# Pooled attention of the third layer with its two images side by side on the partitions

## The diff under test

The two images get partitions 0 to 63 and 64 to 127 wherever the pooled attention has 64 channels. `q1` and `energy` become column tiles (image 1 in columns 64 to 127 of the array), the products that read `py1` and `e_out` become row tiles (image 1 in rows 64 to 127). `py1` and `e_out` are then each made by one instruction over 128 partitions for both images. The bias row that was a 65th channel of `py1` becomes a separate product of one row into the same bank (`mixed_bias`), issued ahead of `q1`. `narrow` is loaded twice, and scales and biases that are needed on both halves are spread by small products in the preparation and copied to `twice`. The list of `own_points` is cut at 1 and 5 instead of 2 and 6.

```diff
 POINTS = 4
-POINT_ORDER, POINTS_AHEAD = (1, 2, 0, 3), (2, 6)
...
         ffw = sb("ffw", [C, len(DENSE[0]), TAPS, C])
-        narrow = sb("narrow", [C2, KX * C4 + C2])
...
         half_m2 = res[:, 0]
-        py1 = sb("py1", [C2 + 1, B, PX])
-        mix = sb("mix", [C2 + 1, C2 + C4])
+        py1 = sb("py1", [C, PX])
+        mix, mix_row, twice = sb("mix", [C, C2 + C4]), sb("mix_row", [1, C2 + C4]), sb("twice", [C, 3])
         py2_row = sb("py2_row", [KX * C4, B, PX])
         py2 = sb("py2", [KX * C4, B, PH * PW + 4])
         tx = sb("tx", [C, B, 2, TXW])
-        e_out = sb("e_out", [C2, B, EW])
...
 
-            return PB[0:C2, 4 * b + 3, PX:PX + EW]
...
                 sp.dma_start(tiles[name][:, :], dram[name]).then_inc(s, 16)
-            sp.dma_start(narrow[:, :], dram["narrow"]).then_inc(narrow_in, 16)
+            both = dram["narrow"][:, :]
...
             pool.wait_ge(zeroed, 14)
-            pool.memset(py1[C2:C2 + 1], 1.0).then_inc(zeroed, 1)
-            pool.memset(mix[C2:C2 + 1, 0:C2], 0.0).then_inc(zeroed, 1)
-            pool.wait_ge(zeroed, 16)
...
 
-            for b in range(B):
-                act.wait_ge(q1_pe, b + 1)
-                act.activation(py1[0:C2, b], PB[0:C2, 4 * b, 0:PX], ACT.Relu, bias=bn(bn_bias, 3, 0, C2), scale=bn(bn_scale, 3, 0, C2)).then_inc(py1_act, 1)
+            act.wait_ge(mix_dve, 4)
+            act.wait_ge(q1_pe, B)
+            act.activation(py1[:, :], PB[:, 0, 0:PX], ACT.Relu, bias=twice[:, 1:2], scale=twice[:, 0:1]).then_inc(py1_act, 1)
             act.wait_ge(mixed_pe, 2)
...
-            act.wait_ge(energy_pe, 2)
-            act.activation(e_out[:, 1], energy(1), ACT.Identity, bias=col("p1b", 0, C2)).then_inc(eout_act, 1)
...
                 dve.wait_ge(narrow_in, 16)
-                dve.tensor_copy(mix[0:C2, 0:C2], p1).then_inc(mix_dve, 1)
+                dve.tensor_copy(mix[:, 0:C2], p1).then_inc(mix_dve, 1)
                 dve.wait_ge(fold_pe, 1)
-                dve.tensor_tensor(mix[0:C2, C2:C2 + C4], q2[:, 0:C4], PB[0:C2, 3, 0:C4], ALU.mult).then_inc(mix_dve, 1)
-                dve.tensor_copy(mix[C2:C2 + 1, C2:C2 + C4], PB[C2:C2 + 1, 3, 0:C4]).then_inc(mix_dve, 1)
+                dve.tensor_tensor(mix[:, C2:C2 + C4], q2[:, 0:C4], PB[:, 3, 0:C4], ALU.mult).then_inc(mix_dve, 1)
+                dve.tensor_copy(mix_row[:, C2:C2 + C4], PB[0:1, 3, C4:2 * C4]).then_inc(mix_dve, 1)
+                dve.tensor_copy(twice[:, :], PB[:, 3, 2 * C4:2 * C4 + 3]).then_inc(mix_dve, 1)
...
             dve.wait_ge(energy_pe, 1)
-            dve.tensor_scalar(e_out[:, 0], energy(0), col("p1b", 0, C2), None, ALU.add).then_inc(eout_dve, 1)
+            dve.tensor_scalar(e_out[:, :], PB[:, 5, PX:PX + EW], twice[:, 2:3], None, ALU.add).then_inc(eout_dve, 1)
...
-            mm(PB[0:C2, 3, 0:C4], bn(bn_scale, 4, 0, C4).to_broadcast([C4, C2]), ident[0:C4, 0:C4], start=True, stop=True, tile_position=(0, 0))
-            mm(PB[C2:C2 + P1, 3, 0:C4], bn(bn_bias, 4, 0, C4).to_broadcast([C4, P1]), ident[0:C4, 0:C4], start=True, stop=True, tile_position=(0, C2),
-               skip_group_check=True).then_inc(fold_pe, 1)
+            mm(PB[:, 3, 0:C4], bn(bn_scale, 4, 0, C4).to_broadcast([C4, C]), ident[0:C4, 0:C4], start=True, stop=True, tile_position=(0, 0))
+            mm(PB[0:P1, 3, C4:2 * C4], bn(bn_bias, 4, 0, C4).to_broadcast([C4, P1]), ident[0:C4, 0:C4], start=True, stop=True, tile_position=(0, 0), skip_group_check=True)
+            for b in range(B):
+                to = PB[C2 * b:C2 * b + C2, 3, 2 * C4:2 * C4 + 3]
+                mm(to[:, 0:2], ident[0:C2, 0:C2], small[0:C2, 15:22:6], start=True, stop=True, tile_position=(0, C2 * b), skip_group_check=True)
+                ins = mm(to[:, 2:3], ident[0:C2, 0:C2], col("p1b", 0, C2), start=True, stop=True, tile_position=(0, C2 * b), skip_group_check=True)
+            ins.then_inc(fold_pe, 1)
...
-            pe.wait_ge(zeroed, 16)
-            pe.wait_ge(mix_dve, 3)
+            pe.wait_ge(zeroed, 15)
+            pe.wait_ge(mix_dve, 4)
...
+            def mixed_bias(b):
+
+                for h in range(2):
+                    mm(mixed(b)[:, h], one[0:1].to_broadcast([1, C]), mix_row[:, :], start=h == 0, stop=False, skip_group_check=True)
+
+            mixed_bias(1)
+            pe.wait_ge(sum3_dve, B)
+            mixed_bias(0)
             for b in range(B):
                 pe.wait_ge(x4_act, b + 1)
-                mm(PB[0:C2, 4 * b, 0:PX], q1, x4[:, b], start=True, stop=True).then_inc(q1_pe, 1)
+                mm(PB[C2 * b:C2 * b + C2, 0, 0:PX], q1, x4[:, b], start=True, stop=True, tile_position=(0, C2 * b), skip_group_check=True).then_inc(q1_pe, 1)
             for b in range(B):
                 for h in range(2):
                     ins = pe.transpose(PB[:, 4 * b + 1, C * h:C * h + C], x4[:, b, C * h:C * h + C], ident)
                 ins.then_inc(turn_pe, 1)
-            for b in range(B):
-                pe.wait_ge(py1_act, b + 1)
-                for h in range(2):
-                    ins = mm(mixed(b)[:, h], py1[:, b, C * h:C * h + C], mix[:, :], start=True, stop=True, skip_group_check=True)
-                ins.then_inc(mixed_pe, 1)
-            for b in range(B):
-                mm(PB[0:KX * C4, 4 * b, PX:2 * PX], q2, py1[0:C2, b], start=True, stop=True).then_inc(q2_pe, 1)
-            for b in range(B):
-                pe.wait_ge(tx_dve, b + 1)
-                pe.wait_ge(mixed_dve if b == 0 else mixed_act, 2)
-                for h in range(2):
-                    ins = mm(energy(b), tx[:, b, h, 0:C2], tx[:, b, h, C2:TXW], start=h == 0, stop=h == 1)
-                ins.then_inc(energy_pe, 1)
+            pe.wait_ge(py1_act, 1)
+            for h in range(2):
+                for b in range(B):
+                    at = C2 * b
+                    ins = mm(mixed(b)[:, h], py1[at:at + C2, C * h:C * h + C], mix[at:at + C2, :], start=False, stop=True, tile_position=(at, 0), skip_group_check=True)
+                    if h == 1:
+                        ins.then_inc(mixed_pe, 1)
+            for b in range(B):
+                at = C2 * b
+                mm(PB[0:KX * C4, 4 * b, PX:2 * PX], q2[at:at + C2, :], py1[at:at + C2, :], start=True, stop=True, tile_position=(at, 0), skip_group_check=True).then_inc(q2_pe, 1)
+            pe.wait_ge(tx_dve, B)
+            pe.wait_ge(mixed_dve, 2)
+            pe.wait_ge(mixed_act, 2)
+            for h in range(2):
+                for b in range(B):
+                    ins = mm(energy(b), tx[:, b, h, 0:C2], tx[:, b, h, C2:TXW], start=h == 0, stop=h == 1, tile_position=(0, C2 * b), skip_group_check=True)
+            ins.then_inc(energy_pe, 1)
             own_points(range(0, POINTS_AHEAD[0]))
-            for b in range(B):
-                pe.wait_ge(eout_dve if b == 0 else eout_act, 1)
-                mm(fine(b), e_out[:, b, 0:C], e_out[:, b, C:EW], start=True, stop=True).then_inc(fine_pe, 1)
+            pe.wait_ge(eout_dve, 1)
+            for b in range(B):
+                at = C2 * b
+                mm(fine(b), e_out[at:at + C2, 0:C], e_out[at:at + C2, C:EW], start=True, stop=True, tile_position=(at, 0), skip_group_check=True).then_inc(fine_pe, 1)
             own_points(range(*POINTS_AHEAD))
             for b in range(B):
                 pe.wait_ge(attn_dve, b + 1)

```

More of the change, by code:

```diff
@@ L60 @@
 POINTS = 4
-POINT_ORDER, POINTS_AHEAD = (1, 2, 0, 3), (2, 6)
+POINT_ORDER, POINTS_AHEAD = (1, 2, 0, 3), (1, 5)
 LN_EPS, BN_EPS, NORM_MIN, SUM_MIN = 8e-8, 1e-5, 1e-12, 1e-35
@@ L138, in build @@
         ffw = sb("ffw", [C, len(DENSE[0]), TAPS, C])
-        narrow = sb("narrow", [C2, KX * C4 + C2])
+        narrow = sb("narrow", [C, KX * C4 + C2])
         q2, p1 = narrow[:, 0:KX * C4], narrow[:, KX * C4:KX * C4 + C2]
@@ L213, in build @@
         tx = sb("tx", [C, B, 2, TXW])
-        e_out = sb("e_out", [C2, B, EW])
+        e_out = sb("e_out", [C, EW])
         low, esum, erec = sb("low", [C, B]), sb("esum", [C, B]), sb("erec", [C, B])
@@ L255, in build @@
         unit_dve, unit_act, used_dve, used_act = (sem(n) for n in ("unit_dve", "unit_act", "used_dve", "used_act"))
-        q1_pe, py1_act, fold_pe, mix_dve, q2_pe, py2_act, turn_pe, tx_dve, mixed_pe, mixed_dve, mixed_act, energy_pe, eout_dve, eout_act, fine_pe, low_dve, exp2_act, \
+        q1_pe, py1_act, fold_pe, mix_dve, q2_pe, py2_act, turn_pe, tx_dve, mixed_pe, mixed_dve, mixed_act, energy_pe, eout_dve, fine_pe, low_dve, exp2_act, \
             attn_dve, gw_pe, gw_act, fus_pe, x5_dve = (sem(n) for n in (
                 "q1_pe", "py1_act", "fold_pe", "mix_dve", "q2_pe", "py2_act", "turn_pe", "tx_dve", "mixed_pe", "mixed_dve", "mixed_act", "energy_pe", "eout_dve",
-                "eout_act", "fine_pe", "low_dve", "exp2_act", "attn_dve", "gw_pe", "gw_act", "fus_pe", "x5_dve"))
+                "fine_pe", "low_dve", "exp2_act", "attn_dve", "gw_pe", "gw_act", "fus_pe", "x5_dve"))
```

(22 more changed lines are left out.)

## What the kernel has to compute

```python
def _L2_conv_ref(x, ...):                                    # C = 128, C2 = 64, C4 = 32
    py1 = relu(_bn(_conv1x1(x, q1_w, q1_b), bn1...))         # 64 channels
    py2 = relu(_bn(_conv1x1(py1, q2_w, q2_b), bn2...))       # 32 channels
    pq1, pk1 = py1.reshape(B, C2, -1), x.reshape(B, C, -1)
    e1 = einsum('bcn,bdn->bcd', pq1, pk1)
    e1 = (einsum('oc,bcd->bod', p1_w, e1) + p1_b[None, :, None]).transpose(0, 2, 1)
    pq2 = py2.reshape(B, C4, -1)
    e2 = einsum('bcn,bdn->bcd', pq2, py1.reshape(B, C2, -1)).transpose(0, 2, 1)
    e2 = einsum('oc,bcd->bod', p1_w, e2) + p1_b[None, :, None]
    energy = einsum('bce,bed->bcd', e1, e2)
    attention = softmax(max(energy, axis=-1, keepdims=True) - energy, axis=-1)
    out = gamma[0] * einsum('bcd,bdn->bcn', attention, pq2) + x
    return relu(_bn(conv3x3(out, fus_w) + fus_b, bn3...))
```

## The kernel as it stood

| | before |
| --- | --- |
| time, median of 3 runs | 162.28 us (161.95 to 162.46) |
| profiled execution, its own time | 162.21 us |
| span of its slowest core | 160.4 us (all cores 159.7 to 160.4) |
| granted TensorE clock, all cores | 0.989 to 1.000 |
| TensorE matmul busy | 151.9 us (95%) in 1317 instructions |
| VectorE busy | 124.7 us (78%) |
| ScalarE busy | 97.5 us (61%) |
| GpSimd busy | 24.7 us (15%) |
| chain that ended last | TensorE 81%, VectorE 13%, ScalarE 2%, issue 2% |

### One profiled run, no edit

One profiled execution on the slowest core, in us unless ns is written; L12 is line 12 of the kernel. 1 busy time (PEld: TensorE's weight loads), 2 busy tenths in 40 slices (PEclk: granted clock), 3 DMA queues, 4 the chain that ended last, 5 costly groups with the idle time before them and its releaser, 6 DMA issues.

```text
span 160.4 us, 3342 instructions; the slowest of 8 cores (159.7 to 160.4 us)
## 1 busy us (share of the span) xinstructions
PE 151.9 (95%) x1317; PEld 96.4 (60%) x1317; DVE 124.7 (78%) x314; ACT 97.5 (61%) x218; POOL 24.7 (15%) x50
## 2 busy tenths in 40 slices
PE   6988999899999999999999999999999996999993
PEld 2676665466897887654655443455555453768772
DVE  1796688999689999664699993799999996243782
ACT  3887559733252353452499992799999994440280
POOL 6296060940000031000000000000000004510000
PEclk9999999999999999999999999999999999999999
DMA  3712894000000000000000000000000000000001
GB/s 101 234 59 66 208 270 166 2 4 0 4 0 4 0 0 0 0 0 4 0 2 4 0 0 0 0 4 2 0 0 4 0 0 2 4 2 0 0 0 65
DMA packets 2357, 4.86 MB, mean 30 GB/s; under 512 B 483, under 2 KB 1317, under 8 KB 2341
## 3 DMA queue, kind: packets, MB, share of 16 engines
q1 hardware_dynamic: 2063, 4.37, 9.4%
q10 hardware_dynamic: 278, 0.27, 0.5%
HBM read 4.32 MB, written 0.32 MB: 29 GB/s over the span
## 4 chain that ended last, share of the span: by engine, by line
PE 81%; DVE 13%; ACT 2%; issue 2%; POOL 0%; POOLq 0%
PE PB L1277 19%; PE PB L1267 15%; PE PB L1243 9%; PE PB L1045 4%; PE PB L1404 4%; DVE x L728 3%; DVE prob L843 2%; PE PB L1255 2%; PE PB L1309 2%; PE PB L1107 2%; PE PB L1445 2%; PE PB L1069 1%; PE PB L1237 1%; ACT prob L534 1%; PE PB L1453 1%
## 5 line engine op out<-in xcount | busy, mean ns | idle before, releaser
L925 DVE TENSOR_SCALAR prob<-t,adder_pack 128x512 f32<-128x512 f32 (+1 forms) x86 | 33.0, 470 | 0.1
L1277 PE MATMUL PB<-products,adder_pack 128*32 128x512 f32 x104 | 30.5, 603 | 0.4 <-ACT products L626 0.4
L1277 PE MATMUL PB<-prob,adder_pack 128*32 128x512 f32 x152 | 30.6, 597 | 0.0
L626 ACT ACTIVATE products<-PB,n3a 128x512 f32<-128x512 f32 x52 | 30.2, 885 | 0.5 <-DVE t L971 0.5
L1267 PE MATMUL PB<-prob,adder_pack 128*32 128x512 f32 (+1 forms) x110 | 20.8, 561 | 0.0
L1267 PE MATMUL PB<-products,adder_pack 128*32 128x512 f32 (+1 forms) x66 | 19.5, 555 | 0.0
L925 DVE TENSOR_SCALAR prob<-t2p,adder_pack 128x512 f32<-128x512 f32 x45 | 17.9, 488 | 0.1
L626 ACT ACTIVATE products<-t2p,n2a 128x512 f32<-128x512 f32 x27 | 16.8, 722 | 1.5 <-issue 1.5
L1243 PE MATMUL PB<-x2p,ffw 128*128 128x256 f32 x72 | 17.4, 382 | 0.0
L1277 PEld LDWEIGHTS PB<-prob,adder_pack 128*32 128x32 f32 x152 | 13.1, 108 | 5.8 <-DVE prob L925 1.8
L1243 PEld LDWEIGHTS PB<-x2p,ffw 128*128 128x128 f32 x72 | 13.1, 189 | 1.7
(11 more groups left out here) (279 smaller groups left out, 265.6 us busy)
## 6 DMA issues: line engine op xcount, KB each, us to landing
ffw<-in_dw SPq DMA_DIRECT2D x2, 576.0 KB, 6.8
late_pack<-in_late SPq DMA_DIRECT2D x1, 864.0 KB, 9.8
adder_pack<-in_adder SPq DMA_DIRECT2D x1, 407.5 KB, 8.2
attn_pack<-in_attn SPq DMA_DIRECT2D x1, 386.0 KB, 6.0
ffn_pack<-in_ffn SPq DMA_DIRECT2D x1, 320.0 KB, 3.0
depth_pack<-in_depth SPq DMA_DIRECT2D x1, 274.0 KB, 7.1
x_raw<-in_x SPq DMA_DIRECT2D x2, 128.0 KB, 2.8
pos_rows<-postab SPq DMA_DIRECT2D x1, 256.0 KB, 3.4
```

The lines of the kernel that those rows point to most:

```text
L626: act.activation(slot[:, 0:PX] if len(src.shape) == 2 else slot, src, ACT.Abs, bias=bias, scale=0.5).then_inc(unit_act, 1)
L925: dve.tensor_scalar(slot[:, 0:PX] if len(src.shape) == 2 and src.shape[-1] == PX else slot, src, w, None, ALU.max).then_inc(unit_dve, 1)
L1277: ins = mm(PB[P1 * j:P1 * j + P1, 3], sel32[:, P1 - 1 - u % P1:2 * P1 - 1 - u % P1], slot, start=False, stop=False, tile_position=(0, P1 * ...
```

## Forecast, written ahead of the run

TensorE was taken to set the time where the change acts; 1.5 us back in the attention against 0.6 us for the preparation gave 0.9 us less, 161.4 us, between 160.6 and 162.3 us.

## Measured

About level: a run takes 0.26% more time than it did.

The changed kernel takes 162.9 us (median of 8 runs, 162.59 to 163.06), the kernel before 162.4 us beside it (8 runs, 161.95 to 162.52): ratio 1.0026, interval 1.0014 to 1.0038. It is 0.3% slower. The profiled execution took 162.86 us; its slowest core spans 161.1 us, TensorE's matmuls are busy 153.4 us (95%).

What follows compares the result with a forecast made beforehand.

Steps and rivals of the forecast that it cites:

- Products of two images overlap in the array: In the attention, four products on half the array for two images run side by side: 1.7 us less.
- The gain of the attention: On the attention's path, 1.5 us back, of the 1.7 us less put on its four products.
- The preparation: In the preparation, four more small products, eight TensorE instructions, start second-layer work later: 0.6 us lost.
- The sum: Whole kernel: 1.5 us back in the attention against 0.6 us for the preparation, 0.9 us less, 161.4 us.
- The rival that I named: Attention: row tiles don't overlap, only energy gains 0.5 us, preparation costs 0.9 us; 162.7 us, no separate chance given.

## Review

### Why the prediction was wrong

I forecast 161.4 us, faster; measured were 162.9 us against 162.4 us. The main cause of the outcome: TensorE's granted clock falls to 1.2 GHz for some 3.4 us in the attention, which lengthens a core from about 159.3 us to between 160.8 and 161.3 us, and the slowest core is the time. In each of the 8 executions the slowest core had a low mean clock and such a span; where the clock fell was seen in the one execution that was profiled, on one core. With the eight small bias instructions ahead of the first products made to use all 128 rows of the array in place of one, and nothing else in the attention changed, the kernel took 161.71 us, 0.5% less than the kernel before (interval 0.3 to 0.6%), and no core was that long.

Point by point:

- **Products of two images overlap in the array: right.** I had forecast that four products of the attention (on `py1` with `mix` and with `q2`, then `energy` and `fine`) would take 0.5, 0.5, 0.7 and 0.3 us in place of 0.87, 1.03, 1.23 and 0.56. On a core at full clock the first takes 0.74 us, the third 0.76 and the fourth 0.34; the second is off the chain, four instructions of 256 columns in 0.60 us from the first start to the last end. The Trainium skill, "TensorE: Matmul & The Clock Gate", section "Part 3: Packing small matmuls — row/col tiling", says that matmuls in different row or column tiles run concurrently in the same array. This case's trace agrees, for halves of the array: 8 instructions of 160 columns took 0.76 us where the same 8 had taken 1.23 us.
- **The gain of the attention, forecast as 1.5 us: too large by 0.4 us.** From the start of the sums to the end of the last of the four products a full-clock core needed 7.56 us before (133.18 to 140.74) and needs 5.97 after (133.12 to 139.09), with one 0.48 us piece of the convolution fewer in between, which comes later: 7.56 - 5.97 - 0.48 = 1.11 us. The first product accounts for 0.24 us of the shortfall (0.74 us for 0.5). What I had left out is the second group of bias products, which waits for the sums and stands ahead of q1: q1 starts 1.5 us after the sums begin for 1.2 us before. As q1 itself is 0.4 us shorter, the first of the four products starts only 0.13 us later than before, 2.94 us after the sums begin for 2.81.
- **The preparation, forecast as a loss of 0.6 us: right in kind, 0.43 us in the trace,** and 0.3 us at the end with the kernel before and this preparation alone (160.5 for 160.2 us on full-clock cores).
- **The sum, 0.9 us less: met by a core at full clock, in part by luck.** The two terms as measured give 1.11 - 0.43 = 0.7 us; both were forecast too large, and the misses partly cancel. The median span of such cores is 159.3 us against 160.2 us of the kernel before, and the 0.2 us between 0.7 and 0.9 are not explained. The step that failed is the one from there to the time: I argued on the chain of one core with a clock that stays up, and gave the clock no term. In its place the runs showed, in every execution, a core with a lower mean clock 1.5 us or more above the median of the others, by which the 0.9 us less became 0.5 us more. I did not ask what the shorter, emptier stream of TensorE would do to the clock, on the core where it does most harm.
- **The rival that I named** (row tiles of the two images don't overlap, 162.7 us) comes near the time and for the wrong reason: they overlap. The products with `q2`, in row tiles, took 0.60 us from the first start to the last end for four instructions of 256 columns, where they had taken 1.10 us in turn.

What goes with the fall: between the end of the adder block and the first product on `py1`, TensorE of the kernel before waited 1.23 us and then did the two q1 products one after the other in 1.05 us. In the changed kernel the wait holds eight instructions that use one row of the array, it is 0.35 us longer, and q1 of the two images takes 0.65 us side by side. Shown is that with the eight instructions on all rows, at the same durations, no core with a low clock was 0.9 us or more above the others' median (0 of 32 core executions for 17 of 64), that two dummy products in the wait for the sums nearly did the same (3 of 80, and one of these three was seen to fall in the adder block), and that two placed later did not (10 of 64). Those counts say how long a core was and not where its clock fell; in the traces, one core of eight fell in the attention in the changed kernel, one with the two later dummies, and none in the other six kernels that were traced. Not shown is how much of the fall is due to the q1 products lying side by side and how much to the later start; neither was tried by itself.

The trace's busy share did not show the danger. Over 133.5 to 136.4 us, just before the clock fell on the core hit, TensorE was busy 2.49 of 2.90 us; in the kernel before, over 133.0 to 136.4 us on core 0, 2.17 of 3.40 us, and the clock stayed up. Even core 5 of the changed kernel, whose clock stayed up, was busy for 2.54 of the same 2.90 us, hardly more than the core that lost it. The Trainium skill, "TensorE: Matmul & The Clock Gate", section "HAM oscillation — how this bites in real kernels", puts falls of the clock in the middle of a kernel down to TensorE being idle between bursts. By idle time alone the changed kernel, with the shorter idle stretches there, should have done no worse than the kernel before; the measurements say otherwise, and they decide: here the clock fell with no idle stretch over 0.4 us in the 3 us before, and did not fall with one of 1.23 us.

### What to carry to other kernels

When a change makes TensorE's products narrower, shorter or fewer near a wait, the granted clock is a term of the sum, and the busy share does not tell it: look at the rows and columns of each shape. On a program of many cores look at every core's span and clock, since one core that falls sets the time and the median core may still show the gain. A small product that has to be there anyway can be made to use the whole array: here its instructions took as long as before, and making its operand for all partitions cost 0.05 us (full-clock cores 159.5 us for 159.3). A dummy product in a wait costs little as long as the wait hides it; more than that takes the gain away (161.85 us with four, 162.78 us with eight).

### What the hardware showed that I had not expected

- Whether a core's clock falls differs from core to core and from execution to execution, with the same program: 17 of 64 core spans had a low mean clock and were 1.5 us or more above the median. In the profiled execution core 5 ran the same instructions 0.1 us later than core 2, and its clock stayed up.
- What a fall costs depends on where it lies. The kernel before has one of the same length at 102.7 to 106 us in its adder block, where VectorE and ScalarE were busy throughout, on one core of its profiled execution, and that core spans 160.4 us, no more than two others at full clock. From its copy of `t` to its sums it needs 62.8 us, core 0 needs 62.6. Over 208 core spans of that kernel, the 24 with a low clock have a median of 160.6 us, the others 160.2. In the attention 3.4 us at the lower clock cost 1.3 us.
- The dummy products that kept the clock multiply zeros (128x512 in bfloat16), and with four of them no core with a low clock was 0.9 us or more above the others, in 40 core spans: operands of zero were enough here.
- An instruction that uses half of the array in single precision took about as long as one that uses all of it, so that the half left idle shows nowhere in the busy time: of 256 columns, 384 ns on average for one of q1's on 64 columns of the array, 388 and 396 ns for two groups of the convolution's on 128, all in the kernel before.
